# Tokens routed to the experts in two halves that share part-filled tiles, with the scores computed from stationary centroids

**Profile.** One profiled execution on the slowest core, in us unless ns is written; L12 is line 12 of the kernel. 1 busy time (PEld: TensorE's weight loads), 2 busy tenths in 40 slices (PEclk: granted clock), 3 DMA queues, 4 the chain that ended last, 5 costly groups with the idle time before them and its releaser, 6 DMA issues.

```text
span 631.4 us, 17923 instructions
## 1 busy us (share of the span) xinstructions
PE 502.5 (80%) x7132; PEld 391.0 (62%) x7132; DVE 551.0 (87%) x696; ACT 359.8 (57%) x866; POOL 286.6 (45%) x215
## 2 busy tenths in 40 slices
PE   2999887075636699897988899979999989989653
PEld 1998775043414477675775778657776758867333
DVE  6986999998898979897998969897999995899883
ACT  3776645245323257676755667665757556666490
POOL 3220688888883032333453533232353533355163
PEclk9999958687877699998999999998999989999877
DMA  9999916444445766667698666664696866767799
GB/s 247 328 374 291 307 36 214 101 102 102 105 101 114 156 144 136 124 143 144 123 212 167 144 136 119 144 136 91 139 186 139 174 123 132 145 140 147 186 237 189
DMA packets 89793, 102.25 MB, mean 162 GB/s; under 512 B 6576, under 2 KB 72688, under 8 KB 85872
## 3 DMA queue, kind: packets, MB, share of 16 engines
q0 software_dynamic: 23888, 47.34, 40.9%
q1 hardware_dynamic: 65728, 53.73, 29.6%
q10 hardware_dynamic: 96, 0.03, 0.0%
HBM read 46.39 MB, written 28.47 MB: 119 GB/s over the span
## 4 chain that ended last, share of the span: by engine, by line
PE 56%; POOL 17%; issue 10%; ACT 8%; DVE 5%; DMA 4%; ACTq 0%; SPq 0%; POOLq 0%; DVEq 0%
POOL xs_dram L467 16%; PE part_ps L815 15%; PE bank L841 9%; PE bank L851 8%; PE bank L781 6%; PE part_ps L740 4%; ACT WW L633 3%; PE part_ps L828 3%; DMA WW<-w_dram 2%; PE bank L733 2%; PE bank L792 2%; PE bank L833 2%; PE bank L777 1%; DMA EXY<-Bb 1%; ACT x_bg L582 1%
## 5 line engine op out<-in xcount | busy, mean ns | idle before, releaser
L815 PE MATMUL part_ps<-EXY,ident 32*32 32x384 f32 x4096 | 133.7, 550 | 48.1 <-DVE OO L1133 38.9
L1108 DVE TENSOR_TENSOR EXY<-EXY,VW 128x2048 f32<-128x2048 f32 x64 | 146.4, 2290 | 19.1 <-ACT EXY L620 13.4
L473 POOL DMA_INDIRECT z_dram<-XH x72 | 130.0, 1806 | 48.6 <-ACT XH L640 31.9
L815 PEld LDWEIGHTS part_ps<-EXY,ident 32*32 32x32 f32 x4096 | 72.0, 109 | 93.1 <-issue 69.3
L467 POOL DMA_INDIRECT xs_dram<-XH,slot x64 | 101.8, 1590 | 50.6 <-DVE slot L1035 31.4
L676 ACT ACTIVATE parts<-part_ps 128x1536 f32<-128x1536 f32 x32 | 46.4, 1450 | 129.3 <-PE part_ps L815 129.3
L488 POOL DMA_DIRECT2D EXY<-Bb x29 | 26.5, 915 | 193.9 <-DVE Bb L1064 193.9
L633 ACT ACTIVATE WW<-bank,WW 128x128 f32<-128x128 f32 x288 | 82.6, 382 | 24.8 <-PE bank L841 24.8
L1060 DVE TENSOR_TENSOR EXY<-QK 128x2048 f32<-128x2048 f32 x32 | 73.2, 2288 | 24.1 <-PE part_ps L815 23.4
L841 PE MATMUL bank<-WW 128*128 128x128 f32 x576 | 83.5, 291 | 11.6 <-ACT WW L633 8.9
L841 PEld LDWEIGHTS bank<-WW 128*128 128x128 f32 x576 | 76.5, 206 | 16.3 <-issue 13.6
(11 more groups left out here) (135 smaller groups left out, 660.1 us busy)
## 6 DMA issues: line engine op xcount, KB each, us to landing
EXY<-Bb POOLq DMA_DIRECT2D x29, 1024.0 KB, 8.0
WW<-w_dram SPq DMA_DIRECT2D x72, 258.0 KB, 2.8
xs_dram<-Bb POOLq DMA_DIRECT2D x6, 780.0 KB, 10.8
XH<-xs_dram SPq DMA_DIRECT2D x72, 65.0 KB, 2.6
EXY<-in_L_attn_x SPq DMA_DIRECT2D x8, 512.0 KB, 5.6
x_bg<-in_L_attn_x SPq DMA_DIRECT2D x8, 512.0 KB
z_dram<-EXY SPq DMA_DIRECT2D x8, 512.0 KB, 9.7
out<-in_L_attn_x SPq DMA_DIRECT2D x8, 512.0 KB, 8.2
```

The costliest lines, as they stand in the source:

```text
L473: pool.indirect_dma_start(out=z_dram, in_=ysb[:, k % NYS, :], in_offset=None, out_offset=bass.IndirectOffsetOnAxis(ap=xs[:, k % NXS, D + 1 ...
L815: ins = pe.matmul(part_ps[cols, i, 0:3 * N], ident[rows, rows], triple(n)[rows, :, key * N:(key + 1) * N], start=(g == 0), stop=(g == H // ...
L1108: ins = dve.tensor_tensor(view(triple(n)[:, ev_at(n) + d, :]), view(triple(n)[:, e_at(n), :]), keys(VW[:, m, d, 0, p0:p0 + HP, :]), ALU.mult)
```

**Old kernel.**

| | before |
|---|---|
| time, median of 3 runs (range) | 631.33 us (629.09 to 635.02) |
| the profiled execution: its own time | 633.14 us |
| its span in the profile | 631.4 us |
| mean granted clock of TensorE | 0.904 |
| TensorE matmuls busy | 502.5 us, 80% |
| VectorE busy | 551.0 us, 87% |
| ScalarE busy | 359.8 us, 57% |
| GpSimd busy | 286.6 us, 45% |

**Task.**

```python
xn = _layernorm(x)
# attention part: q, k, v, w from xn @ w_qkvw, 16 heads, softmax(q @ k.T * scale) @ v, times w, @ w_out
s = attn(xn, w_qkvw, w_out)
# expert part
feats = xn.reshape(-1, 128)
expert = argmax(feats @ centroids.T, axis=1)          # one of 8 for each token
alpha = sigmoid(sum(feats * centroids[expert]))
h = layernorm(feats) * gamma[e] + beta[e]             # e = expert of the token
ys = feats + relu(h @ W1[e].T + b1[e]) @ W2[e].T + b2[e]
g = silu(alpha * ys + (1 - alpha) * feats)
out = x + s * g
```

**Patch.** Tokens are routed in two halves of 32 blocks. The first half fills, for each expert, its whole tiles (over all experts never fewer than 24, `EARLY`), and its remainder goes into a tile of that expert's own, one of the last eight (`OWN`); the second half fills up that tile first and then tiles of its own. So there are still 72 tiles. The scatters of the two halves count on two semaphores, 27 of 64 are issued ahead of the rounds and the others in rounds 0 to 8, and the tiles stand in rounds 2 to 28 instead of 7 to 28. The routing arithmetic of the second half stands between the first two rounds' products.

In the first phase the scores are computed with the centroids as weights: four matmuls of 256 columns in four column groups, whose result is copied and transposed back by two transposes, in place of eight matmuls of 8 columns. The first two groups' transposes are kept as the `xnT` of the attention, so that the first block of x is neither loaded nor normalised nor transposed again, and the first two units of q, k, v, w are computed inside the phase. Half of the second normalisation goes to GpSimd. The store of the x copy to `out` waits for the first half's slots.

```diff
+ACT_ROWS = 4
+FIRST_UNITS = 2
 NG = NT // GT
+TH = NT // 2
+EARLY = TH - E
+OWN = FT - E
 
...
-FFN_AT = 7
-FFN = [0] * FFN_AT + [4] + [2, 3, 3, 3, 3, 4, 3, 4] * 2 + [3, 4, 3, 4, 4]
+FFN_AT = 2
+FFN = [0] * FFN_AT + [2, 2, 3, 3, 2, 3] + [2, 2, 2, 2, 3, 4, 2, 4] * 2 + [2, 2, 3, 4, 4]
 FFN += [0] * (NS - len(FFN))
 assert sum(FFN) == FT
 DVE_ADDS = 3
-SCATTERS = (21, 9, 9, 9, 8, 8)
+SCATTERS = (7, 7, 5, 3, 3, 3, 3, 3, 3)
+SCATTER_FIRST = NT - sum(SCATTERS)
...
+    return (0, 0, 1) if step_uses(n) else (0, 1, 2)
 
...
+        def home(t):
+
+            return (t + TH) % NT
+
         xn_st = [v.rearrange("p (k d) -> p k d", k=GT) for v in (flat[:, (NG + n) * G:(NG + n + 1) * G] for n in range(NXN))]
-        xnT_g = QK[:, :, :, :, :, :].rearrange("p a b c r h -> p (a b c r h)")[:, 0:GT * P]
+        xnT_g = flat[:, 15 * G:15 * G + GT * P]
+        scT = flat[:, 13 * G + 4 * D:13 * G + 6 * D]
...
             def load_xs(k):
+                if k == EARLY:
+                    sp.wait_ge(scattered[1], 16 * TH)
...
             def load_w1(k):
+                if k == EARLY:
+                    sp.wait_ge(ids_ready, 2)
...
             load_bg(1)
+            sp.wait_ge(route_ready, 1)
             for g in range(NG):
                 sp.dma_start(outf[g * GT * P:(g + 1) * GT * P, :], xf[g * GT * P:(g + 1) * GT * P, :]).then_inc(x_out, 16)
...
             sp.dma_start(w1_dram.rearrange("(e p) c -> p e c", p=P), W1s.rearrange("p (e c) -> p e c", c=W1C))\
                 .then_inc(w1_out, 16)
-            sp.wait_ge(route_ready, 2)
+            sp.wait_ge(ids_ready, 1)
             sp.wait_ge(w1_out, 16)
...
+            def second_norm(g):
+                pool.wait_ge(rs2_ready, g + 1)
+                for k in range(ACT_ROWS, GT):
+                    ins = pool.tensor_scalar(xhat[:, home(g * GT + k), 0:D], xn_st[g % NXN][:, k, :], rs2[:, g % 3, k:k + 1], None,
+                                             ALU.mult)
+                ins.then_inc(xhat_pool, 1)
...
-            pool.wait_ge(route_ready, 1)
-            pool.wait_ge(xhat_ready, NG)
             def add_score(n):
 
                 pool.wait_ge(prod_ready, n + 1)
                 pool.dma_start(triple(n)[:, e_at(n), :], Bb[:, :], accum_op=ALU.add).then_inc(added, 16)
 
-            t = 0
-            for step, count in enumerate(SCATTERS):
-                for _ in range(count):
-                    scatter(t)
-                    t += 1
-                if step + 1 < len(SCATTERS):
-                    add_score(step + DVE_ADDS)
-            for n in range(NXN):
-                pool.wait_ge(xn_out[n], 16 * ((NG + NXN - 1 - n) // NXN))
-
+            pool.wait_ge(route_ready, 1)
+            pool.wait_ge(xhat_ready, NG // 2)
+            for t in range(SCATTER_FIRST):
+                scatter(t)
+            later = iter(range(SCATTER_FIRST, NT))
             done = 0
             for n in range(NS):
-                if len(SCATTERS) - 1 <= n < NS - DVE_ADDS:
+                if n < NS - DVE_ADDS:
                     add_score(n + DVE_ADDS)
+                for t in itertools.islice(later, SCATTERS[n] if n < len(SCATTERS) else 0):
+                    if t == TH:
+                        pool.wait_ge(route_ready, 2)
+                        pool.wait_ge(xhat_ready, NG)
+                    scatter(t)
+                if n == 1:
+                    for k in range(NXN):
+                        pool.wait_ge(xn_out[k], 16 * ((NG + NXN - 1 - k) // NXN))
                 upto = sum(FFN[:n + 1])
...
+            def copy_scores(g):
+                act.wait_ge(scores_full, g + 1)
+                act.activation(scores[:, g * GT:(g + 1) * GT, :].rearrange("p (i m) e -> p m i e", m=2),
+                               scores_ps.rearrange("p (m i e) -> p m i e", m=2, i=4)[:, :, :, 0:E], ACT.Copy).then_inc(sc_ready, 1)
+
+            def second_norm(g, s):
+                act.wait_ge(rs2_ready, g + 1)
+                for k in range(ACT_ROWS):
+                    ins = act.activation(xhat[:, home(g * GT + k), 0:D], xn_st[g % NXN][:, k, :], ACT.Copy,
+                                         scale=rs2[:, s, k:k + 1])
+                ins.then_inc(xhat_ready, 1)
+
+            def exp_max(h):
+                act.wait_ge(mx_ready, h + 1)
+                act.activation(emx[:, h * TH:(h + 1) * TH], mx[:, h * TH:(h + 1) * TH], ACT.Exp, scale=-1.0).then_inc(emx_ready, 1)
+
+            def group(g, s):
+                act.wait_ge(var2, g + 1)
+                act.activation(dev2[:, s, :], sq[:, s, :], ACT.Sqrt, bias=eps[:, 0:1]).then_inc(dev_2, 1)
+                if g == NG - 1:
+                    exp_max(0)
+                if g:
+                    second_norm(g - 1, (s - 1) % 3)
+                if g > FIRST_UNITS:
+                    evac_first(g - 1 - FIRST_UNITS)
+                for j in range(2):
+                    act.wait_ge(xnT_ps, g * 2 + j + 1)
+                    src, dst = work[j][:, :], xnT_g[:, 512 * j:512 * j + 512]
+                    if g < 2:
+                        src = src.rearrange("p (b h a) -> p b h a", b=2, h=H)
+                        dst = tok_of(range(4 * g + 2 * j, 4 * g + 2 * j + 2))
+                    elif j == 0:
+                        act.wait_ge(sc_ps, g)
+                    act.activation(dst, src, ACT.Copy).then_inc(xnT_sb, 1)
+                if g:
+                    copy_scores(g - 1)
+                act.wait_ge(sc_ps, g + 1)
+                act.activation(scT, out_ps[:, 0:2 * P], ACT.Copy).then_inc(scT_ready, 1)
+
+            def evac_first(f):
+
+                evac("qkvw", f // 4, f % 4, (hT_ps, y_ps)[f % 2], f // 4)
+
+            deviation(0, 0)
+            deviation(1, 1)
+            group(0, 0)
+            for g in range(1, NG - 1):
+                deviation(g + 1, (g + 1) % 3)
+                group(g, g % 3)
...
-            def group(g, s):
-                first = g == 0
-                pe.wait_ge(xn_ready, g + 1)
-                for j in range(2):
-                    if not first:
-                        pe.wait_ge(xnT_sb, g * 2 + j - 1)
-                    for k in range(4):
-                        ins = pe.transpose(work[j][:, k * P:(k + 1) * P], xn_st[g % NXN][:, 4 * j + k, :], ident[:, :])
-                    ins.then_inc(xnT_ps, 1)
-                if not first:
-                    pe.wait_ge(sc_ready, g)
-                for k in range(GT):
-                    if k % 4 == 0:
-                        pe.wait_ge(xnT_sb, g * 2 + k // 4 + 1)
-                    ins = pe.matmul(out_ps[:, k * E:(k + 1) * E], xnT_g[:, k * P:(k + 1) * P], cT,
-                                    start=True, stop=True)
-                ins.then_inc(sc_ps, 1)
-
-            for g in range(NG):
-                group(g, g % 3)
-            def transpose_w(u):
...
+            def scores_back(g):
+
+                pe.wait_ge(scT_ready, g + 1)
+                if g:
+                    pe.wait_ge(sc_ready, g)
+                for m in range(2):
+                    ins = pe.transpose(scores_ps[:, m * P:(m + 1) * P], scT[:, m * P:(m + 1) * P], ident[:, :])
+                ins.then_inc(scores_full, 1)
+
+            def group(g):
+                pe.wait_ge(xn_ready, g + 1)
+                for j in range(2):
+                    if g:
+                        pe.wait_ge(xnT_sb, g * 2 + j - 1)
+                    for k in range(4):
+                        ins = pe.transpose(work[j][:, k * P:(k + 1) * P], xn_st[g % NXN][:, 4 * j + k, :], ident[:, :])
+                    ins.then_inc(xnT_ps, 1)
+                if g:
+                    scores_back(g - 1)
+                pe.wait_ge(xnT_sb, g * 2 + 2)
+                for i in range(4):
+                    src = xnT_g[:, i * 2 * P:(i + 1) * 2 * P] if g >= 2 else \
+                        xnT[:, :].rearrange("p (h b a) -> p b h a", h=H, a=H)[:, 4 * g + i, :, :]
+                    ins = pe.matmul(out_ps[i * Q4:(i + 1) * Q4, 0:2 * P], smallT[:, 0:Q4], src, start=True, stop=True)
+                ins.then_inc(sc_ps, 1)
+
+            def first_units(f):
+
+                if f == 0:
+                    pe.wait_ge(w_in, 16)
+                if f >= 2:
+                    copied("qkvw", (f - 2) // 4, (f - 2) % 4)
+                fill("qkvw", f // 4, f % 4, (hT_ps, y_ps)[f % 2], f // 4)
+
+            def count_tokens(h):
+
+                of = slice(h * TH, (h + 1) * TH)
+                pe.wait_ge(oh_ready, h + 1)
+                for e in range(E):
+                    ins = pe.matmul(ahead_ps[h][0:TH, e:e + 1], ohb[:, of, e], onesb[:, 0:1], start=True, stop=True)
+                ins.then_inc(prefix_ps, 1)
+                pe.matmul(prefix[h], tri[:, :], ohb[:, of, :], start=True, stop=False)
+
+            def count_ahead(h):
+
+                pe.wait_ge(ahead_ready, h + 1)
+                pe.matmul(prefix[h], onesb[0:TH, :], ahead[:, 0:TH * E], start=False, stop=True)
```

(184 more changed lines are left out.)

221 lines of the change are left out of this document (66 added, 155 removed).

**Outcome.** Change in run time: +2.3%.

The kernel after the change took 644.48 us (median of 4 runs, 642.68 to 646.89) against 630.21 us for the kernel before (median of 4 runs, 627.41 to 635.02). The kernel before has one more run here than in the table of its profile. The ratio is 1.0234, with a 95% interval of 1.0191 to 1.0278: 2.3% slower. A ratio leaves out executions more than 1.5% above the kernel's fastest one, so it can differ from the quotient of the medians, which are over all runs. The profiled executions have spans of 641.7 us (changed kernel) and 631.4 us (before); the one of the kernel before took 633.14 us, 2.9 us more than its median, so the spans differ by 10.3 us where the medians differ by 14.3.

A forecast was written before the change was run, and what follows sets the result against it. VectorE was taken to bound the early rounds, with TensorE stretching the later ones. 631.3 us, less 24 for late rounds, plus 4 for early ones, less 4 at the start, gave about 608 us; range 595 to 621 in 8 cases of 10.

The forecast's parts named there:

- start, up to product 3: VectorE's path from last group through routing to first product: cheaper scores, later half-routing, more small operations; 4 us net gain.
- early rounds with tiles (products 3 to 10): Rounds gaining 2.4 tiles, 6.5 us, on 8.5 us of TensorE work in about 15 us: 4 us of new waits.
- late rounds (products 10 to 31): 22 loaded rounds: 1.1 us each back from the wait for part_ps, 2 to 3 us more from small waits; 22 to 26 us.
- Twice as many small operations: Routing at the start: more small operations run, against cheaper scores and half the routing coming later; inside the 4 us net gain.
- The spread of the tiles: 12 tiles moved into rounds 2 to 6, a late round falling from 3.3 to 2.7: 24 us gain less 4 us.
- the wait for the exponential: VectorE's wait for exp in the rounds: claimed to stay, with no gain counted.
- The way to the other side: Scatters and score additions too late for round 2's tiles; TensorE delays sums of rounds 2 to 7, 30 us: 638 us; slower 0.04.
- 2.4 us for a scatter: Spacing of the first half's 32 scatters, waits included, used in the case for a slower kernel.

The follow-up runs named there:

- b2 and the reciprocal early: Changed kernel with GpSimd's b2 preparation ahead of its second normalisation of groups 4 to 7, and VectorE's group 7 reciprocal inside the first half's routing: 632.82 us, ratio 1.0078.

**Why the prediction was wrong.**

The prediction said 608 us, a gain of 23, and the kernel took 644.48 against 630.21 us. In the following table product 3 is VectorE's first score product of round 3, and so on; the measured column compares one profile of each kernel, whose spans differ by 10.3 us where the medians differ by 14.3, so a term is good to a few us.

| term | forecast | measured |
|---|---|---|
| start, up to product 3 | -4 us | +18.0 us |
| early rounds with tiles (products 3 to 10) | +4 us | +3.2 us |
| late rounds (products 10 to 31) | -24 us | -15.9 us |
| from product 31 to the end | 0 | +5.0 us |
| sum | -24 us | +10.3 us |

**The start was the step that failed.** The prediction compared VectorE's old path through the routing, 13 us, with a shorter one, and took the first product as the mark: 4 us won. The start lost 18.0 us. The prediction did not follow the queue of GpSimd, to which the change gives 32 normalisations and, behind them, the preparation of b2, the experts' second bias. GpSimd works its queue in order; its last normalisation waited for a VectorE reciprocal at 62.33 us that stands behind the first half's routing, so the b2 transfers, issued at 34.2 us in the kernel before, left at 69.1 us, and VectorE stood still from 64.7 to 78.0 us. This is the main cause of the measured outcome: with the preparation of b2 put back ahead of the last 16 of those normalisations, and nothing else changed, the kernel took 631.07 us, a ratio of 1.0073 to the kernel before where the changed one has 1.0234. The code shows it, in lines of the change that the diff above leaves out: VectorE's wait for `b2_ready` stays ahead of its products (all but the very first), and on GpSimd the new normalisations stand ahead of what signals it.

```diff
+            for g in range(NG // 2, NG):
+                second_norm(g)
             pool.wait_ge(b2_in, 16)
...
-            dve.wait_ge(zeroed, 16 * (FT // FILL))
             dve.wait_ge(b2_ready, 48)
+            dve.wait_ge(xhat_pool, NG)
```

The Trainium skill, in "Perfetto Trace Analysis", section "Tensor Engine Instruction (MATMUL, LD_WEIGHTS)", calls ScalarE, VectorE and GpSimd strict first-in-first-out. By that rule GpSimd's b2 work could not overtake, and the trace agrees: GpSimd sat idle for 7.34 us ahead of its last normalisation with the b2 work behind it, which it did at 37.2 us in the kernel where that stood in front.

**The routing of the second half was under-priced.** "Twice as many small operations" was put into a net gain of 4 us. They take 11.0 us of VectorE between products that follow without a gap, against a first product that starts 6.4 us earlier. With b2 early and ten of them done three times the kernel took 641.34 us against 631.07, so such work is not absorbed. That the prediction called the early rounds VectorE's, and still did not charge them with VectorE work that was only moved, was the inconsistency.

**The spread of the tiles was right in sign and too large in size.** The forecast took back the whole wait of a round's first product for TensorE's sums (1.1 us a round) in 22 rounds and 2 to 3 us more; these add up to 26 to 27 us, not to the 22 to 26 it states. A late round did fall from 3.3 tiles to 2.7, and VectorE waited less: 9.0 us for the sums in 240 us, against 16.2. But the wait fell by less than half; and the wait for the exponential, which I had said would stay, did (7.6 us against 8.1). With the old list of tiles in the changed kernel the time was 653.41 us, so the spread, early and late rounds together, is worth 10 to 12 us and not 20. Why the rest of the late rounds' wait for the sums remains, though TensorE is busy only 205.6 of 240 us there, was not tested.

**The last stretch was put at nothing and cost 5.0 us.** The prediction passed over a line of the change, the new place of a round's sums behind the second tile on TensorE in place of the third. It delays the last expert tile, ScalarE's copy of its result, and the exponential queued behind that copy: 21.4 us behind the last round's first product, against 16.6 us before. With the sums behind the third tile again from round 10 on, and b2 early, the last stretch took 63.4 us against 67.3 with b2 early alone, and the kernel 627.92 us, a ratio of 0.9986 against 1.0073. Whether the sums' place also costs time between products 10 and 31, the profiles don't show.

**The charge for the early rounds was right net, by luck: two errors cancel.** Rounds 3 to 10 took 3.2 us more than before. But with the old list, without tiles up to round 6, they took 102.7 us in the changed kernel, not the 109.6 of the kernel before, where VectorE waited 6.8 us, three times between 149 and 201 us, for the transfers that add the two score products, queued on GpSimd among the scatters. The page's row of the kernel before:

```profile
L1064 DVE TENSOR_TENSOR Bb<-QK 128x2048 f32<-128x2048 f32 x32 | 73.2, 2286 | 6.9 <-DMA EXY<-Bb 6.8
```

The tiles cost 10 us there, and 7 us of other waits went.

**The way to the other side named the wrong chain.** It had the scatters too late for the tiles of round 2, TensorE holding the sums back by 30 us in all, and gave 638 us; that this lies nearer to the measured time is luck. The scatters did start late, at 71.05 us; but up to product 10 VectorE waited only 4.2 us for the sums, and with the scatters sent from 62.38 us on, and b2 early, the kernel took 632.82 us, no better than with b2 early alone. Its 2.4 us for a scatter was also too much: the idle time it counted holds one wait of 31.4 us before the first scatter, and without it a scatter and its gap take 1.9 us in the kernel before and 1.8 us in the changed one. What would have led to the measured time is the question of what else signals the semaphores that VectorE waits on before its first products.

**What to carry to other kernels.**

When work is handed to an engine that has time to spare, list what stands behind it in that engine's queue and who waits for that. Here GpSimd was busy 45% of the time, but the last four of the 32 small operations given to it had to wait for VectorE; that held back three transfers of 2 KB behind them, and these held back VectorE for 13.3 us. On the engine that leads, moving work is not removing it: 11.0 us of second-half routing ate the 6.4 us head start of splitting the routing. And a line of a change that looks like a detail of order wants a term of its own: the sums one tile earlier cost 4 us at the end of the kernel, where the number of tiles had not changed.

**What the runs showed of the hardware.**

- **GpSimd beside VectorE.** Four GpSimd operations on 128x128 values took 2.34 us beside VectorE's normalisation, which reads one tensor, and 4.30 us when the first of them started 0.2 us behind VectorE's product of two 128x2048 inputs. Of these 4.30 us the first operation took 2.56 and the others 0.60 each, as they do elsewhere; the product ran for the first 2.1 us. Beside small VectorE operations with two inputs of 128x256, in the kernel with b2 and the reciprocal early, the four took 2.58 us (spans of GpSimd in a profile are rough). The Trainium skill, in "GPSIMD Engine Reference", section "1. Specifications", says that GpSimd's interfaces to the on-chip memory are shared with VectorE and contend with VectorE instructions that have two inputs there; the trace agrees, at 4.30 against 2.34 us.
- **TensorE's clock in the first phase.** The new score matmuls need far less of TensorE, and late in the phase its clock fell. The windows of the kernel before, then of the kernel after:

```profile
36.00:46.00 10.00, 10.00 (x47) 9.70 (x48) 9.29 (x50) 7.96 (x26) 0.00 (x0) 1.00 1.03 383
46.00:56.00 10.00, 10.00 (x48) 9.41 (x47) 4.87 (x19) 7.35 (x23) 0.00 (x0) 1.00 0.96 287
```

```profile
36.00:46.00 10.00, 4.20 (x38) 3.17 (x34) 9.69 (x46) 6.35 (x21) 6.05 (x12) 0.92 1.01 371
46.00:56.00 10.00, 6.32 (x38) 4.61 (x38) 3.76 (x17) 4.10 (x10) 2.34 (x4) 0.67 1.03 375
```

With TensorE busy all the time the granted clock was 1.00, the 2.4 GHz level. In the changed kernel it was 1.00 as well while the groups followed one another, with TensorE busy 6.32 of 10 us (15 to 25 us) and 7.95 of 11 (25 to 36 us), and up to 42.2 us. Then TensorE waited 4.02 us for the next group, and from 46.2 to 51.0 us its clock was 0.50, the 1.2 GHz level. A group's eight transposes took 1.09 us at 38.68 us and 1.97 us at 46.26 us, behind that wait. At 52.32 us VectorE had waited 6.12 us for the token counts, which stand behind those transposes. What the clock's share of this wait was, no run isolated. The Trainium skill's page "TensorE: Matmul & The Clock Gate", section "What's actually happening", states that the clock follows how busy TensorE has been and is either 1.2 or 2.4 GHz; the rows agree, at 1.00 before the wait and 0.50 behind it.
- **The first phase hardly got faster.** In the kernel before, TensorE set the pace, with a group every 5.28 us (39.25, 44.53, 49.81 us), while VectorE, ahead of it, needed 4.92 us for one (normalisations at 15.56, 20.48, 25.39 us). With TensorE's work reduced, VectorE sets it, busy 9.78 of 10 us, but with a group every 5.17 us (15.80, 20.96, 26.13 us). Its groups take longer with GpSimd's normalisations beside them (eight operations 2.25 us against 2.14 without); how much of the 0.25 us comes from these, no run isolated.
